# Third mixture of experts: result rows scattered by (choice, token), then read back, weighed and normed in one stage by tiles

## The diff under test

In the third layer's experts, GpSimd sends each turn's output rows by indirect transfers to the row `choice * 4096 + token` of `c.back`, in the same instruction stream that fetches. The order is: fetch three turns, then for each turn i fetch turn i + 3 and send turn i. The output keeps 18 buffers, one per turn, and SyncE's stores are gone. Four small operations derive the rows to fetch and to send from the list of slots. `stage_combine` and `adaln` are replaced by `stage_combine_norm`, which reads both choices of a tile by plain transfers, four tiles ahead at most, weighs on ScalarE and VectorE, turns, adds to `x_t` and norms, tile after tile. The fourth layer's mixture changes only in using the shared helper and a running count of scatters.

```diff
-        number = c.numbers[:, 0, PAIRS:] if capacity else c.numbers[:, 0, 0:PAIRS]
-        number_by_block = c.numbers[:, 1, PAIRS:] if capacity else c.numbers[:, 1, 0:PAIRS]
+        number = c.numbers[:, 0, PAIRS:] if by_row else c.numbers[:, 0, 0:PAIRS]
+        number_by_block = c.numbers[:, 1, PAIRS:] if by_row else c.numbers[:, 1, 0:PAIRS]
...
+def rows_of_slots(dve, nc, token, scratch, to_i, from_i, listed):
+    nc.vector.tensor_scalar(scratch[:, :], token[:, :], 0.0, 2.0 * TOK + 1.0, ALU.is_equal, ALU.mult).then_inc(listed, 1)
+    dve.wait_ge(listed, 1)
+    nc.vector.scalar_tensor_tensor(scratch[:, :], token[:, :], -1.0, scratch[:, :], ALU.add, ALU.add).then_inc(listed, 1)
+    dve.wait_ge(listed, 2)
+    nc.vector.tensor_copy(to_i[:, :], scratch[:, :]).then_inc(listed, 1)
+    dve.wait_ge(listed, 3)
+    nc.vector.tensor_scalar(from_i[:, :], to_i[:, :], TOK - 1, None, ALU.bitwise_and).then_inc(listed, 1)
...
+def stage_combine_norm(c, from_layer, gates, layer, k_shift, k_scale, sync=None, pool_=None):
...
+        got, first, both = sb("got", [P, 4, 2, 4, P]), sb("first", [P, 2, 4, P]), sb("both", [P, 2, 4, P])
+        sq, lv, xn, eps = sb("sq", [P, 2, TILE]), sb("lv", [P, 2, TILE]), sb("xn", [P, 2, TILE]), sb("eps", [P, 1])
+        tr_ps, xc_ps, var_ps = psum("tr_ps", 2), psum("xc_ps", 4), psum("var_ps", 2)
...
+            @block.sync
+            def _(sp):
+                sp.wait_ge(c.scattered, c.scatters)
+                for t in range(NT):
+                    if t >= 4:
+                        sp.wait_ge(both_ready, 4 * (t - 3))
+                    for choice in range(2):
+                        row = choice * TOK + t * TILE
+                        sp.dma_start(got[:, t % 4, choice, :, :],
+                                     c.back[row:row + TILE, :].rearrange("(k p) d -> p k d", p=P)).then_inc(got_in[t], 16)
+                if sync:
+                    sync(sp)
+
+            if pool_:
+                block.gpsimd(pool_)
+
+            @block.tensor
+            def _(pe):
+                def turn(t):
+                    pe.wait_ge(both_ready, 4 * t + 4)
+                    if t >= 2:
+                        pe.wait_ge(x_ready, t - 1)
+                    for j in range(4):
+                        mm = nc.tensor.transpose(tr_ps[:, t % 2, j * P:(j + 1) * P], both[:, t % 2, j, :], c.ident[:, :])
+                    mm.then_inc(turned, 1)
...
+                for k in range(NT + 2):
+                    if k < NT:
+                        turn(k)
+                    if 1 <= k <= NT:
+                        center(k - 1)
+                    if k >= 2:
+                        variance(k - 2)
+
+            @block.scalar
+            def _(act):
+                def weigh_first(t):
+                    act.wait_ge(got_in[t], 32)
+                    if t >= 2:
+                        act.wait_ge(both_ready, 4 * (t - 1))
+                    for j in range(4):
+                        k = 4 * t + j
+                        nc.scalar.activation(first[:, t % 2, j, :], got[:, t % 4, 0, j, :], ACT.Copy,
+                                             scale=gates[:, 0, k:k + 1]).then_inc(first_ready, 1)
...
+                weigh_first(0)
+                for k in range(NT + 2):
+                    if k + 1 < NT:
+                        weigh_first(k + 1)
+                    if 1 <= k <= NT:
+                        square(k - 1)
+                    if k >= 2:
+                        deviation(k - 2)
+
+            @block.vector
+            def _(dve):
+                stt = nc.vector.scalar_tensor_tensor
+
+                def weigh_both(t):
+                    if t >= 2:
+                        dve.wait_ge(turned, t - 1)
+                    for j in range(4):
+                        k = 4 * t + j
+                        dve.wait_ge(first_ready, k + 1)
+                        stt(both[:, t % 2, j, :], got[:, t % 4, 1, j, :], gates[:, 1, k:k + 1], first[:, t % 2, j, :],
+                            ALU.mult, ALU.add).then_inc(both_ready, 1)
+
+                def add_to_x(t):
+                    dve.wait_ge(turned, t + 1)
+                    stt(c.x_t[:, at(t)], tr_ps[:, t % 2, :], c.mod[:, from_layer, GB, t:t + 1], c.x_t[:, at(t)], ALU.mult,
+                        ALU.add).then_inc(x_ready, 1)
...
+                for k in range(NT + 3):
+                    if k < NT:
+                        weigh_both(k)
+                    if 1 <= k <= NT:
+                        add_to_x(k - 1)
+                    if k >= 3:
+                        normed(k - 3)
+                dve.wait_ge(h_ready, NT)
...
-        stage_dispatch(c, "r2", E, index, gates, token, prefetch, of_block=of_block)
+        stage_dispatch(c, "r2", E, index, c.gates, token, prefetch, of_block=of_block, by_row=True)
...
-            xs, xt, out = sb2("xs", [P, 3, U, P]), sb2("xt", [P, 2, TILE]), sb2("out", [P, 2, TILE])
+            xs, xt, out = sb2("xs", [P, 3, U, P]), sb2("xt", [P, 2, TILE]), sb2("out", [P, TURNS, U, P])
+            empty, to_i, from_i = sb2("empty", [P, NB]), sb2("to", [P, NB], I32), sb2("from", [P, NB], I32)
             g, w1s, w2s = (sb2(n, [P, 3, F * P]) for n in ("g", "w1s", "w2s"))
...
-            stored = [sem(f"stored{k}") for k in range(2)]
 
             @block.gpsimd
             def _(pool):
-                for i in range(TURNS):
+                def fetch(i):
                     if i >= 3:
                         pool.wait_ge(x_turned, i - 2)
                     for u in range(U):
                         n = i * U + u
                         nc.gpsimd.indirect_dma_start(
                             xs[:, i % 3, u, :], None, c.sent[0:TOK, :],
-                            bass.IndirectOffsetOnAxis(token[:, n:n + 1], 0)).then_inc(c.fetched[i % 3], 16)
+                            bass.IndirectOffsetOnAxis(from_i[:, n:n + 1], 0)).then_inc(c.fetched[i % 3], 16)
                         c.fetches[i % 3] += 16
 
-            @block.sync
-            def _(sp):
+                def send(i):
+                    pool.wait_ge(out_ready, i + 1)
+                    for u in range(U):
+                        n = i * U + u
+                        nc.gpsimd.indirect_dma_start(
+                            c.back[0:2 * TOK, :], bass.IndirectOffsetOnAxis(to_i[:, n:n + 1], 0), out[:, i, u, :], None,
+                            bounds_check=2 * TOK - 1, oob_is_err=False).then_inc(c.scattered, 16)
+                        c.scatters += 16
+                pool.wait_ge(listed, 4)
+                for i in range(3):
+                    fetch(i)
                 for i in range(TURNS):
-                    sp.wait_ge(out_ready, i + 1)
-                    at = i * U * P
-                    sp.dma_start(c.back[at:at + U * P, :].rearrange("(u p) d -> p u d", p=P),
-                                 out[:, i % 2, :].rearrange("p (u d) -> p u d", d=P)).then_inc(stored[i % 2], 16)
-                for k in range(2):
-                    sp.wait_ge(stored[k], 16 * (TURNS // 2))
+                    if i + 3 < TURNS:
+                        fetch(i + 3)
+                    send(i)
 
...
                 def copy_out(i):
                     dve.wait_ge(o_mm, (i + 1) * U)
-                    if i >= 2:
-                        dve.wait_ge(stored[i % 2], 16 * (i // 2))
-                    nc.vector.tensor_copy(out[:, i % 2, :], o_ps[:, i % 2, :]).then_inc(out_ready, 1)
+                    nc.vector.tensor_copy(out[:, i, :, :].rearrange("p u d -> p (u d)"),
+                                          o_ps[:, i % 2, :]).then_inc(out_ready, 1)
+                rows_of_slots(dve, nc, token, empty, to_i, from_i, listed)
                 dve.wait_ge(loaded, 16 * 2)
...
-        stage_combine(c, tag, 2, index, gates, c.back[0:NB * P, :])
...
-        stage_dispatch(c, "r3", E, index, gates, token, prefetch, capacity=capacity, per=PER)
+        stage_dispatch(c, "r3", E, index, gates, token, prefetch, capacity=capacity, per=PER, by_row=True)
...
-                sp.wait_ge(c.scattered, 16 * ALL)
+                sp.wait_ge(c.scattered, c.scatters + 16 * ALL)
...
-        adaln(c, 3, SA, CA, weights, ones)
+        stage_combine_norm(c, 2, c.gates, 3, SA, CA, weights, ones)
```

More of the change, by code:

```diff
@@ L95, in __init__ @@
         self.mixtures = 0
-        self.scattered = ctx.enter_context(nc.semaphore("scattered"))
+        self.scattered, self.scatters = ctx.enter_context(nc.semaphore("scattered")), 0
+        self.gates = sb("gates", [P, 2, KT])
         self.gathered = [ctx.enter_context(nc.semaphore(f"gathered{t}")) for t in range(NT)]
@@ L312, in stage_dispatch @@
 def stage_dispatch(c, tag, experts, index, gates, token, prefetch, of_block=None, logits_bias=False, capacity=None,
-                   per=None):
+                   per=None, by_row=False):
     nc, ins = c.nc, c.ins
@@ L593, in _, with sb, psum, sem @@
                     mm.then_inc(sum_turned, 1)
```

(83 more changed lines are left out.)

## The computation

```python
def _L2_ffn_ref(x, gate_w, w1, w2):
    probs = jax.nn.softmax(x @ gate_w, axis=-1)
    topw, topi = jax.lax.top_k(probs, 2)
    topw = topw / topw.sum(axis=-1, keepdims=True)
    combine = (jax.nn.one_hot(topi, E, dtype=x.dtype) * topw[..., None]).sum(axis=-2)
    def body(acc, params):
        w1_i, w2_i, cw = params
        h = jax.nn.gelu(x @ w1_i, approximate=False)
        return (acc + cw[..., None] * (h @ w2_i), None)
    ...
h = _layernorm(x, axis=-1) * (1 + cb) + sb      # of layer 3
x = x + gb * _L2_ffn_ref(h, ...)
...
h = _layernorm(x, axis=-1) * (1 + ca) + sa      # of layer 4, ahead of its attention
```

## Baseline

| | us |
|---|---|
| time before, median of 3 runs (2510.89 to 2519.37) | 2514.82 |
| the profiled execution: its own time | 2525.91 |
| its span in the trace | 2524.0 |
| TensorE busy | 1892.3 (75%) |
| VectorE busy | 1448.0 (57%) |
| GpSimd busy | 1071.7 (42%) |
| ScalarE busy | 875.1 (35%) |

### Its profile

The page is one execution under the profiler, slowest core; times in us unless marked ns, Lnnn a source line. Parts: engine busy times, 40 slices in busy tenths (PEclk is TensorE's granted clock), DMA queues, the critical chain, the costliest instruction groups (busy, mean ns, idle before and its releaser), DMA issues. The chain is left out here.

```text
span 2524.0 us, 31564 instructions
## 1 busy us (share of the span) xinstructions
PE 1892.3 (75%) x11422; PEld 1137.2 (45%) x11489; DVE 1448.0 (57%) x2089; ACT 875.1 (35%) x1571; POOL 1071.7 (42%) x684
## 2 busy tenths in 40 slices
PE   5888888765999455558881498879715799878799
PEld 3333333222359222227661266679702466537554
DVE  0589898996641688876452365623225466635134
ACT  2655556432321311133230333535404245354221
POOL 0768686860000588851656333154275112011320
PEclk9899999998985555566895699679957799876799
DMA  4434333431000000002242100212221566413011
GB/s 166 140 127 143 126 142 127 148 119 68 1 1 1 3 0 0 1 0 84 73 84 57 31 1 1 100 44 66 48 53 45 126 156 164 112 34 133 25 60 59
DMA packets 100376, 181.14 MB, mean 72 GB/s; under 512 B 18105, under 2 KB 66117, under 8 KB 96030
## 3 DMA queue, kind: packets, MB, share of 16 engines
q1 hardware_dynamic: 89921, 158.09, 19.8%
q0 software_dynamic: 10304, 21.04, 3.7%
HBM read 139.87 MB, written 38.90 MB: 71 GB/s over the span
## 5 line engine op out<-in xcount | busy, mean ns | idle before, releaser
L2991 POOL TENSOR_TENSOR ma_dbu<-ma_dtu,ma_bsb 128x1024 f32<-128x1024 f32 x128 | 300.9, 2357 | 116.6 <-DVE ma_state L3029 116.5
L3029 DVE TENSOR_TENSOR_SCAN ma_state<-ma_da_ps,ma_dbu 128x1024 f32<-128x1024 f32 x128 | 292.2, 2283 | 65.6 <-ACT ma_da_ps L2838 65.2
L2706 PE MATMUL ma_y_ps<-ma_hc,ident 128*128 128x512 f32 x512 | 246.8, 604 | 1.1 <-DVE ma_hc L3038 1.1
L1317 POOL TENSOR_TENSOR h_pr<-h_qk 128x1664 f32<-128x1664 f32 x32 | 117.5, 3673 | 305.2 <-ACT h_vd L1398 305.2
L2838 ACT ACTIVATE ma_da_ps<-ma_dt,ma_a 128x512 f32<-128x512 f32 x256 | 169.4, 685 | 164.8 <-DVE ma_state L3029 164.5
L554 POOL DMA_INDIRECT m_got<-slots_back,m_index x128 | 121.5, 949 | 107.2 <-ACTq L549 68.8
L3038 DVE TENSOR_TENSOR ma_hc<-ma_state,ma_c_ps 128x1024 f32<-128x1024 f32 x128 | 156.2, 1220 | 16.1 <-PE ma_c_ps L2691 10.7
L2448 DVE TENSOR_REDUCE L3a_neg<-L3a_mx_ps 128x4 f32<-128x512 f32 x128 | 88.0, 688 | 100.5 <-PE L3a_mx_ps L2279 100.3
L591 PE MATMUL m_c_tr_ps<-ident,m_both 128*128 128x128 f32 x64 | 17.8, 435 | 159.7 <-DVE m_both L578 159.7
L2706 PEld LDWEIGHTS ma_y_ps<-ma_hc,ident 128*128 128x128 f32 x512 | 98.7, 193 | 84.9 <-issue 64.5
L2691 PE MATMUL ma_c_ps<-ma_bc,ma_pick 96*128 96x512 bf16 x256 | 78.7, 389 | 73.2 <-DVE ma_hc L3038 73.1
(11 more groups left out here) (408 smaller groups left out, 4494.2 us busy)
## 6 DMA issues: line engine op xcount, KB each, us to landing
ma_bsb<-ma_b_rows SPq DMA_DIRECT2D x128, 512.0 KB, 3.6
m_w<-in_m_w SPq DMA_DIRECT2D x6, 2048.0 KB, 12.5
slots_back<-m_out SPq DMA_DIRECT2D x38, 256.0 KB, 2.4
L3a_q<-L_q_parts SPq DMA_DIRECT2D x48, 192.0 KB
L3a_k<-L_k_parts SPq DMA_DIRECT2D x48, 192.0 KB
L_out<-L3a_o_sb SPq DMA_DIRECT2D x32, 256.0 KB, 3.5
slots_sent<-r_rows SPq DMA_DIRECT2D x24, 256.0 KB, 2.5
spread<-zeros SPq DMA_DIRECT2D x4, 1024.0 KB, 10.1
```

What stands on the lines that cost most here:

```text
L1317: return eng.tensor_tensor(pr1[:, n % 2, h0:h1, :, :], q.unsqueeze(2).to_broadcast(shape), k.unsqueeze(1).to_broadcast(shape), ALU.mult)
L2706: mm = nc.tensor.matmul(y_ps[:, t, :], c.ident[:, :], hc[:, n % 2, part_of(t)], start=False, stop=(j % NS == NS - 1))
L2991: tt(dbu[:, n % 3, :], dtu[:, h, :], bsb[:, n % 4, :], ALU.mult).then_inc(S["dbu_ready"], 1)
L3029: nc.vector.tensor_tensor_scan(state[:, n % 2, :], da_of(n).rearrange("p t n -> p (t n)"), dbu[:, n % 3, :], 0.0, ALU.mult, ALU.add).then_ ...
```

## A guess before measuring

A closed loop through GpSimd's sends and fetches bounds the experts: fourteen turns of 16 us, ending about 1936 us; a joined stage of about 47 us puts the norm's end at 1983 instead of 1936, so 2562 us, range 2535 to 2595.

## On the chip

The kernel now needs 2.6% more time.

The changed kernel takes 2580.97 us, median of four runs (2576.30 to 2584.07), against 2515.19 us before (also four runs; the 2514.82 us given ahead of the prediction is the median of three of them): a ratio of 1.026, with a 95% interval of 1.0234 to 1.0286. That is 65.8 us more.

A forecast was written before the change was run, and what follows sets the result against it.

The forecast's parts named there:

- one stage of about 47 us: Reading back joined with the norm after the third layer's experts: 4 us a tile, fill of 11, start of 4.
- the doubled issues of GpSimd: Third layer's experts: eight issues a turn at about 1.27 us each, 10.2 us, above the old turn of 8.32.
- a turn would take 16 us: Third layer's experts: eight issues and about 6 us of waiting in a closed loop, twice the old turn.
- a wait of about 6 us: Third layer's experts: GpSimd's wait each turn for an output copied out only after the rows of the fetch just issued.
- two idle times of 6.94 and 5.32 us: Fourth layer, same order of fetches and sends: GpSimd idles 6.94 and 5.32 us before each send.
- fourteen loops: Third layer's experts: fourteen turns of 16 us, after sixteen fetches in at about 1680, bring the last fetch to 1904.
- the chain that the forecast named: Third layer's experts: closed loop of send, fetch, landing, transposes, copies; 16 us a turn with the eight issues.
- the last fetch would be in at 1904 us: Third layer's experts: fetches in at about 1680, then fourteen loops of 16 us, bring the last fetch to 1904.
- the last send landed at 1936: End of the third layer's experts: eleven blocks at 2.1 us and the last send with its landing, about 1936.
- the norm done at 1983: End of the joined stage of about 47 us: about 1983 instead of 1936, 47 us later.
- if only GpSimd's issue rate counted: Third layer's experts: fetches far enough ahead, 10.2 us a turn, about 2482 us; chance of faster 0.12.
- The rival by which the scatters cost the time: Third layer's experts, experiments' rival: scatters cost 8.9 us a turn, order doesn't matter, time stays at 2580; no chance given.

## Review

### Why the prediction was right

The forecast was 2562 us in a range of 2535 to 2595; the kernel takes 2580.97 us, 66 us more than before where 47 were forecast.

The main cause of the slower time is the order of GpSimd's sends and fetches, closed to a loop by VectorE's order of copies. In each turn GpSimd fetches turn i + 3 and then waits for the output of turn i, and VectorE copies that output out only behind the rows of turn i + 3. So every turn waits through the latencies of the fetch just issued: landing, transposes, the matmuls behind them, two copies. In the changed kernel GpSimd waited 114.5 us for outputs, and a turn took 17.2 us where it had taken 8.32. With the send moved back by one turn and nothing else changed, the kernel took 2479.63 us, that wait was 10.1 us and a turn 10.44 us. With VectorE's copy of the output moved ahead of its copy of the rows instead, it took 2488.94 us. Both are a little faster than the kernel before the change, which took 2523.98 us beside them: the ratios are 0.9829 and 0.9864, and their intervals end at 0.9871 and 0.9913. So what the change meant to win is there, if less than 2%.

Point by point:

- That the removed gathers and the norm behind them, 112.5 us in the old trace, would give way to one stage of about 47 us, its start counted: right. From the first transfer to the last norm step it took 39.4 us, and 44.6 us from the end of GpSimd's last send.
- That the doubled issues of GpSimd, 10.2 us a turn, would exceed the old turn of 8.32 us, but that the order would cost more: right. The 10.2 us show where the loop is open, as 10.44 us in the kernel with the send one turn later.
- That a turn would take 16 us, eight issues and a wait of about 6 us, the wait read off two idle times of 6.94 and 5.32 us in the fourth layer's experts, where GpSimd fetches and sends in the same order: the mechanism was right, the size too small. The wait is the term that was mis-sized. From the first send of the experts to the first send of the fifteenth turn, 1687.10 to 1931.29 us, a turn took 17.44 us on average, 7.36 us of it the wait, so fourteen loops took 244 us and not 224. The two idle times stand for the two levels of TensorE's clock. In the old trace the wait of 6.94 us follows three transposes that took 0.90 us, the one of 5.32 us three that took 0.55 us; a third wait of that kind, 7.31 us behind 0.90 us, was not counted (timeline of TensorE and GpSimd, kernel before):

```profile
2379.80 0.90 PE L1090 MATMUL m_xt_ps<-ident,m_xs 128*128 128x128 f32 x3 [4.74 <-DMA m_xs<-slots_sent,m_from]
...
2394.15 0.55 PE L1090 MATMUL m_xt_ps<-ident,m_xs 128*128 128x128 f32 x3 [3.10 <-DMA m_xs<-slots_sent,m_from]
...
2407.26 0.90 PE L1090 MATMUL m_xt_ps<-ident,m_xs 128*128 128x128 f32 x3 [4.71 <-DMA m_xs<-slots_sent,m_from]
...
2412.64 1.02 POOL L1072 DMA_INDIRECT spread<-m_rows,m_to  x1 [7.31 <-DVE m_rows L1199]
```

In the changed kernel all fourteen loops ran at the lower level: TensorE idles 6.3 to 9.0 us ahead of each turn's transposes, the granted clock of the stretch was 0.77 where it had been 1.00, and the step from the transposes to VectorE's copy of the rows took 2.93 us, against 1.66 us at full clock in the kernel with the send one turn later. Fourteen times 1.27 us is 18 of the 20 us, an estimate. The two longer waits alone would have given 10.2 + 6.94 = 17.1 and 10.2 + 7.31 = 17.5 us a turn. That they come so close is in part luck, because the steps of the two loops differ: the chain that the forecast named (send, fetch, landing, transposes, copies) leaves out the eight matmuls behind the transposes, 1.92 us, for which the copy of the rows waits here, and in the fourth layer ScalarE copies the rows right behind the transposes.

- That the last fetch would be in at 1904 us, the last send landed at 1936 and the norm done at 1983: these came at about 1924, 1955 and 1998 us. The first gap, 20 us, is the loop, and the later steps gave back 5 us of it, 4 of them in the joined stage.
- That the kernel would be 33 us faster than before if only GpSimd's issue rate counted (about 2482 us, a ratio of 0.987): this sized the open loop about rightly. The kernel with the send one turn later took 2479.63 us, but beside a kernel before that took 2523.98 us there, so it was some 43 us faster, a ratio of 0.9829.

The rival by which the scatters cost the time through their mere number or by disturbing the fetches falls: with the same transfers interleaved and the send one turn later a turn took 10.44 us and not 17.2, the fetches of the changed kernel landed in 2.5 us in the median, against 2.6 us before the change, and with all 72 scatters behind the last fetch the turns took 8.32 us and the kernel 2505.88 us.

The Trainium skill, "Perfetto Trace Analysis", in "DMA Instruction — SWDGE (GPSIMD)", says that the reported end of a transfer issued by GpSimd is the end of writing its descriptors, not of moving its data. The trace agrees: a fetch has a row of 0.94 us and lands 2.5 us after its start, so the loop can't be read from GpSimd's busy time of 46%, only from the waits.

### What to carry to other kernels

When one engine both feeds a pipeline and carries its results away, follow each wait in its instruction stream to the newest transfer that it hangs on, through the program order of the other engines too: if that is the transfer just issued, the latencies of all the steps add up in every turn. Let results leave one turn later than they could, or copy them out ahead of the next input; with buffers for all turns this cost nothing and was worth 101 us here. A stage in which every engine is half idle can be such a loop, and a stage of the same shape elsewhere in the kernel may already show its price: here the fourth layer's waits of 6.94 and 7.31 us stood for 7.36.

### What the runs showed of the hardware that was not expected

A loop that waits also slows the steps inside it. TensorE's granted clock is 0.77 over the closed loop, 0.97 with the loop open and 1.00 where the fetches run ahead, each a mean over a stretch of its two levels, 1.2 and 2.4 GHz. The four transposes that follow the wait took 1.12 us in the closed loop, behind 6.58 us of idle time, and 0.66 us with the loop open, where TensorE had idled for only 0.79 us. Later in a turn of the closed loop, with TensorE at work again, eight matmuls took 1.06 us where those right behind the transposes had taken 1.92 us. The Trainium skill, "TensorE: Matmul & The Clock Gate", in "What's actually happening", says that the throttled clock is the default and that activity releases it; these rows agree.

GpSimd's fills of memory hold up one operation of VectorE, the norm's last step, and leave the one ahead of it alone. In the kernel before, the last step stretched while the fills ran (timeline of GpSimd and VectorE):

```profile
1914.15 14.42 POOL L2067 MEMSET L3a_k<- 11x4096 bf16 x4
...
1917.87 3.52 DVE L280 TENSOR_SCALAR h_t<-ln_xn,mod 128x512 f32<-128x512 f32 x1
...
1921.31 0.67 DVE L277 TENSOR_TENSOR ln_xn<-ln_xc_ps,ln_lv 128x512 f32<-128x512 f32 x1
...
1922.02 3.10 DVE L280 TENSOR_SCALAR h_t<-ln_xn,mod 128x512 f32<-128x512 f32 x1
...
1925.75 3.10 DVE L280 TENSOR_SCALAR h_t<-ln_xn,mod 128x512 f32<-128x512 f32 x1
...
1929.48 0.55 DVE L280 TENSOR_SCALAR h_t<-ln_xn,mod 128x512 f32<-128x512 f32 x1
```

Three such steps took 3.52, 3.10 and 3.10 us, about as long as one of the four fills (14.42 / 4 = 3.6 us), and 0.55 us as soon as the fills had ended. In the changed kernel the same fills ran while the first rows were awaited, weighed and turned, and only the first of these steps met them:

```profile
1962.83 13.86 POOL L2221 MEMSET L3a_k<- 11x4096 bf16 x4
...
1975.80 1.17 DVE L743 TENSOR_SCALAR h_t<-cn_xn,mod 128x512 f32<-128x512 f32 x1
...
1979.32 0.55 DVE L743 TENSOR_SCALAR h_t<-cn_xn,mod 128x512 f32<-128x512 f32 x1
```

It was held for 0.62 us (1.17 - 0.55), where before it was 8.1 us in three (3.52 + 3.10 + 3.10 - 3 x 0.55). The Trainium skill, "SBUF — State Buffer", in "Who interferes with whom", says that `tensor_scalar` in its faster mode and GpSimd exclude each other for a whole instruction; the rows agree, without showing the mode in which the step ran, and the `tensor_tensor` with one input in PSUM kept its 0.67 us.
